# Second weights of a mixture of experts loaded from ScalarE's DMA queue instead of SyncE's

## The diff under test

SyncE's four loads of second weights in the last step (`second_weights`) are taken out. ScalarE issues the same four blocks (`first_weights`) after the exponentials of heads 0, 1, 5 and 9 of that step, beside the four that it issued already after heads 3, 7, 11 and 15. GpSimd computes the deviations of the last sequence one expert tile sooner.

```diff
             def last_step(b, s):
 
-                second_weights(slice(0, 2), b * H)
                 store_weighed(b - 1)
                 add_maxima(b, s, 2)
-                second_weights(slice(2, 4), b * H)
                 load_few(b - 1)
                 add_maxima(b, s, 3)
-                second_weights(slice(4, 6), b * H)
                 store_inverse(b - 1)
-                second_weights(slice(6, 8), b * H)
                 first_tiles()
                 load_weighed(b - 1)
...
-            def second_weights(es, scored):
-
-                sp.wait_ge(s2_full, scored)
-                sp.dma_start(w2[:, es, :, :], w2v[:, es, :, :]).then_inc(ld_w2, 16)
...
                     if held.attend:
                         exponents(b, h)
-                    if g == 3 and isinstance(b, int) and b == NB - 1:
-                        freed_weights(q)
+                    if isinstance(b, int) and b == NB - 1:
+                        if g == 3:
+                            freed_weights(q)
+                        elif h in (0, 1, 5, 9):
+                            first_weights((0, 1, 5, 9).index(h))
...
+            def first_weights(j):
+
+                es = slice(2 * j, 2 * j + 2)
+                act.wait_ge(s2_full, (NB - 1) * H)
+                act.dma_start(w2[:, es, :, :], w2_in.rearrange("p (e c d) -> p e c d", e=NE, c=FC)[:, es, :, :]).then_inc(ld_w2, 16)
...
             def finish_attention(n):
 
-                if n == 7:
+                if n == 6:
                     deviation_rows(last)
                 elif n == 11:
                     send(last - 1, 1 - s, 0)
```

## The program it belongs to

```python
x = x + attn(layernorm(x))        # softmax(q k^T / sqrt(144)) v, 16 heads, then Wo
xn = layernorm(x)
scores = xn @ gate_w + gate_b
topv, topi = top_k(scores, 2)
gates = softmax(topv)
for e in range(24):
    h = gelu(xn @ w1[e] + b1[e])  # 128 -> 512
    y = h @ w2[e] + b2[e]         # 512 -> 128
    out = out + cw[:, e:e + 1] * y  # cw holds the gates
x = x + out
```

## Where the time went without the edit

| | |
|---|---|
| time, median of 3 runs | 576.74 us (575.67 to 577.53) |
| the profiled execution's own time | 576.37 us |
| its span in the profile | 574.5 us |
| TensorE matmul busy | 524.7 us (91%) |
| VectorE busy | 381.7 us (66%) |
| GpSimd busy | 339.8 us (59%) |
| ScalarE busy | 335.6 us (58%) |
| SyncE's queue (q1) | 63.73 MB, 38.3% of the engines' span |
| ScalarE's queue (q10) | 2.10 MB, 1.2% |
| TensorE's share of the chain that ended last | 66% |
| transfers' share of that chain | 10% |

### One profiled run, no edit

The page is one execution under the profiler, slowest core; times in us unless marked ns, Lnnn a source line. Parts: engine busy times, 40 slices in busy tenths (PEclk is TensorE's granted clock), DMA queues, the critical chain, the costliest instruction groups (busy, mean ns, idle before and its releaser), DMA issues.

```text
span 574.5 us, 16855 instructions
## 1 busy us (share of the span) xinstructions
PE 524.7 (91%) x4372; PEld 397.4 (69%) x4373; DVE 381.7 (66%) x1181; ACT 335.6 (58%) x877; POOL 339.8 (59%) x616
## 2 busy tenths in 40 slices
PE   8799989999999999999999878868999998999975
PEld 5565556666666666666667548857899998999942
DVE  7597788778778877788787635544555554555516
ACT  2236767777677767777676645433355554555634
POOL 6646555777777776777775525555355544565520
PEclk9799999999999999999999989798799998999997
DMA  7435666556555655555544673221122221222047
GB/s 232 131 123 157 177 197 186 150 152 180 155 157 162 173 163 152 154 176 166 157 148 126 202 228 90 57 64 37 39 74 68 56 57 45 64 62 61 2 149 292
DMA packets 64977, 74.95 MB, mean 130 GB/s; under 512 B 13666, under 2 KB 50283, under 8 KB 64800
## 3 DMA queue, kind: packets, MB, share of 16 engines
q1 hardware_dynamic: 58976, 63.73, 38.3%
q0 software_dynamic: 4864, 8.54, 4.4%
q10 hardware_dynamic: 1088, 2.10, 1.2%
HBM read 50.96 MB, written 24.54 MB: 131 GB/s over the span
## 4 chain that ended last, share of the span: by engine, by line
PE 66%; DMA 10%; DVE 6%; SPq 5%; issue 4%; another core or an unknown queue 3%; ACT 2%; POOL 1%; ACTq 0%; DVEq 0%; POOLq 0%
PE s L970 13%; PE s L978 13%; PE s L668 9%; PE pv L706 8%; PE s L694 5%; DMA w<-mrow 3%; PE pm L694 2%; PE pb L731 2%; DVE mx L1200 2%; DMA few<-weighed_out 2%; SPq L461 2%; PE pb L747 2%; PE pb L732 2%; DMA w<-parts_out 1%
## 5 line engine op out<-in xcount | busy, mean ns | idle before, releaser
L1200 DVE TENSOR_REDUCE mx<-s 128x2 f32<-128x512 f32 x256 | 171.3, 684 | 60.8 <-PE s L668 55.1
L1175 ACT ACTIVATE pr<-s,wts 128x128 f32<-128x128 f32 x352 | 100.2, 368 | 96.8 <-PE s L970 77.2
L1914 POOL DMA_INDIRECT results<-pr,ridx x88 | 95.0, 1080 | 87.9 <-DVE pr L1375 54.2
L1019 ACT ACTIVATE pr<-s 128x512 f32<-128x512 f32 x176 | 101.6, 592 | 45.1 <-PE s L694 41.0
L978 PE MATMUL s<-w,pr 128*128 x704 | 98.5, 285 | 10.4 <-ACT pr L1175 8.0
L668 PE MATMUL s<-w 72*128 72x256 bf16 x512 | 99.2, 275 | 4.2 <-DVE mx L1200 2.3
L978 PEld LDWEIGHTS s<-w,pr 128*128 128x128 f32 x704 | 90.4, 201 | 11.7 <-issue 11.7
L1802 POOL DMA_INDIRECT dispatched<-pay,pos x64 | 66.1, 1033 | 32.8 <-DVE pos L1348 22.4
L706 PE MATMUL pv<-pr,vm 128*32 128x256 f32 x1024 | 69.0, 387 | 3.9 <-ACT pr L1019 3.9
L1019 ACT ACTIVATE pr<-pm 128x512 f32<-128x512 f32 x80 | 47.5, 593 | 42.1 <-PE pm L694 36.2
L668 PEld LDWEIGHTS s<-w 72*128 72x128 bf16 x512 | 38.8, 99 | 47.3 <-DVE mx L1200 20.5
(11 more groups left out here) (238 smaller groups left out, 875.5 us busy)
## 6 DMA issues: line engine op xcount, KB each, us to landing
w<-in_w SPq DMA_DIRECT2D x20, 512.0 KB, 4.6
w<-parts_out SPq DMA_DIRECT2D x32, 288.0 KB
w<-parts_out SPq DMA_DIRECT2D x96, 96.0 KB
parts_out<-qkp SPq DMA_DIRECT2D x16, 384.0 KB
tin<-dispatched SPq DMA_DIRECT2D x88, 66.0 KB
weighed_out<-weighed_sb SPq DMA_DIRECT2D x16, 256.0 KB
w<-results SPq DMA_DIRECT2D x6, 512.0 KB, 7.5
outT<-weighed_out SPq DMA_DIRECT2D x16, 128.0 KB
```

The source lines that it names most:

```text
L1019: nc.scalar.activation(pr[h // NG % 2][:, h % NG, :, :], score_banks[score_bank(h)][:, :, :], ACT.Exp, scale=SCALE).then_inc(exp_done, 1)
L1175: last = nc.scalar.activation(hT[t.pair][:, c, :], hps[t.pair][:, :, :].rearrange("p a s -> p (a s)")[:, c * P:(c + 1) * P], ACT.Gelu, bia ...
L1200: nc.vector.tensor_reduce(mx[j % 2][:, g, :], s1[h % 2][:, :, :], AX.X, ALU.max).then_inc(max_done, 1)
L1914: nc.gpsimd.indirect_dma_start(results, bass.IndirectOffsetOnAxis(ap=ridx[t.slot][:, 0:1], axis=0), yo[t.slot], None, bounds_check=TOPK * ...
```

## Measured

New time over old: 1.0054, so slower.

Over 42 runs of each, the changed kernel takes 577.35 us in the median and the kernel before 574.86 us: a ratio of 1.0054, with a 95% interval of 1.0033 to 1.0076. The change makes the kernel slower by 0.54%, about 3.1 us (0.0054 x 574.86). The ratio compares fast runs alone, without those more than 1.5% above the fastest of the same kernel, so it is not the quotient of the two medians (1.0043).

A forecast was written before the change was run, and what follows sets the result against it. The last attention step was taken as bound by head 8's maxima transfer, then ScalarE's waits before its last two exponentials. Savings of 0.7 and 1.3 us less 0.5 us charged gave minus 1.5 us: 575.2 us, range 571.8 to 578.2.

The forecast's parts named there:

- The transfer of head 8's maxima (mrow) no longer behind blocks on its own queue: Last attention step, second pass of scores: most of TensorE's 0.84 us idle ahead of head 8 saved, 0.7 us.
- The engines freer at the step's end: End of the last attention step: earlier requests free the DMA engines, saving 1.3 us of TensorE's 3.88 us wait.
- ScalarE's four issues: Last attention step: four more transfers issued by ScalarE, about 0.4 us each, mostly in idle time; 0.5 us charged.
- The deviations a tile sooner: Deviations of the last sequence: priced at zero, as ScalarE's normalising of the last rows had no idle time ahead.
- The way to the other side: Last step: three blocks at once press on store and maxima, issues precede exponentials; plus 2 us, 578.7 us; slower: 0.21.

## Afterwards

### Why the prediction was wrong

**The main cause.** The prediction summed up to 1.5 us less, and the kernel takes 3.1 us more. The change asks for the second weights earlier, not only on another queue. SyncE's queue had kept the second and third block behind its small transfers simply because it issues in order; ScalarE, whose queue holds none of these transfers, issues four blocks of 512 KB within 3.9 us (317.28 to 321.19 us). The 256 KB store of weighed values, issued in the middle of them, took 7.78 us instead of 4.44 until the load that waits for it was issued, and the scores of head 8, which wait for maxima sent right behind the store, came 1.4 us later. The maxima of head 12 are sent only after that load; TensorE waits 0.89 us for them, where it did not wait before. The sum had no term for the store. The step lost 2.44 us by head 13 (16.41 instead of 13.97 us from the last maxima issued ahead of it) and 2.80 us by the first matmul of an expert tile; measured were 0.54%, 3.1 us.

With the weights moved alone the kernel was 0.93% slower (0.56 to 1.29), and with the same queue but the second to fourth of these blocks asked for later 0.23% (-0.08 to 0.54), with the store back at 4.73 us. With all blocks left on SyncE's queue, but three of them asked for ahead of the store, it was 0.52% slower (0.18 to 0.87), so the loss does not need the other queue.

**The transfer of head 8's maxima (mrow) no longer behind blocks on its own queue: 0.7 us counted as saved.** This step failed. The prediction itself said that no byte goes away and that the engines are shared, and then counted only the queue in which a transfer stands. What the runs follow is how many blocks are asked for around it, on either queue. From the issue of these maxima to the scores that wait for them it took 4.32 us before, with three blocks asked for up to 1 us behind the issue, two of them on SyncE's queue. With three, all on ScalarE's queue, it took 4.29 us, so that leaving the queue saved 0.03 us; with the change's four it took 5.69 us. TensorE's idle time for these maxima went from 0.84 to 2.22 us instead of to 0.14. The Trainium skill says in "DMA: Bandwidth & Descriptors", section "Issuing engines are not separate DMA queues", that transfers issued by the scalar, sync and gpsimd engines run on the same 16 DMA engines and interleave. The trace agrees: with all the weights on ScalarE's queue and none on SyncE's ahead of it, the store still held the chain of waits for 7.76 us, and the DMA share stood at 0.99 to 1.04 from 320 to 326 us.

**The engines freer at the step's end: 1.3 us of TensorE's last wait of 3.88 us counted as saved.** This step failed too. The engines were freer (a DMA share of 0.55 instead of 0.77 from 330 to 342 us), but TensorE's wait at the end of the step was 3.89 us, as before. ScalarE stood 2.92 us and then 1.61 us ahead of the last two exponentials, where it had been 2.91 and 1.61 us. The profile ends the first of these waits with a matmul of scores and the second with a queue that it can't name; fewer transfers shortened neither.

**ScalarE's four issues: a cost of 0.5 us.** Not resolved: 0.5 us is 0.09%. With the same four issues at later heads the kernel was 0.23% slower than before (-0.08 to 0.54), and the scores of head 8 came 8.68 us after the last maxima issued ahead of the step, instead of 8.71.

**The deviations a tile sooner: zero.** Held as far as the runs resolve: moved alone they give a ratio of 1.0008 (0.9971 to 1.0045).

**The way to the other side.** The prediction named what happened: three blocks at once pressing on the store and the maxima, with a step longer by 2 us and a time of 578.7 us. The step is 2.4 to 2.8 us longer; that ScalarE's issues delay its exponentials, the other half of this rival, no run shows. The absolute times say less: they started from 576.74 us, the median of three runs, where 42 runs give 574.86 us. It is by this high start, and by luck, that 577.35 us lies within the 571.8 to 578.2 us of a forecast that went the other way. The rival had the smaller chance because the sum went by the position of a transfer in its queue and not by the times of the requests, which the traces of before could have given: the second block was issued at 324.47 us, after the store at 323.24.

**What stays open.** The number of early blocks is not the whole of it. With four blocks on ScalarE's queue around it the store took 7.78 us until its dependent was issued, with three on SyncE's queue ahead of it and the fourth on ScalarE's right behind 6.43 us; how the engines share between two queues was not isolated. Nor does each ratio follow its trace: with two blocks on SyncE's own queue ahead of the store and the third right behind the maxima, as many early blocks as in the change, the ratio was 1.0000 (0.9971 to 1.0029), though in the one profiled execution the scores of head 8 came 0.85 us later than before.

### What to carry to other kernels

Moving a bulk load to another engine's queue also moves the moment at which it is asked for. Here an in-order queue that mixes bulk with small transfers worked as a throttle; before taking one away, list from the timeline which small, waited-for transfers are issued while the bulk would be in flight, and ask for the bulk behind them. Where executions of one kernel differ by more than the effect, compare distances from a mark inside the trace, and leave the verdict to many runs.

### What the runs showed of the hardware

A 256 KB store that needed 4.4 to 4.7 us until its dependent was issued, with two loads of 512 KB asked for ahead of it, needed 6.5 us with one more in flight on another queue and 7.8 to 8.0 us with two. A transfer of maxima of 6 KB held the chain of waits for 5.72 us with three blocks ahead of it in its own queue and one on ScalarE's, and for 4.28 us before. From the issue of such a transfer to the matmul that waited for it, it took 4.23 to 4.32 us with two or three blocks around it and 5.14 to 5.77 us with four, whichever queue the blocks were on.

At the end of the step ScalarE stands still ahead of its last two exponentials, in the kernel before and in the changed one twice, the second time until a queue that the profile can't name released it. Over the eight traces these waits add up to 4.08 to 4.54 us, and they did not follow the load: 4.53 us with a DMA share of 0.55 from 330 to 342 us (the changed kernel), 4.14 us with 0.80 (the same blocks asked for later). VectorE stood 3.78 us before and 3.74 us after ahead of the same instruction, with the DMA share at 0.94 and 0.54 around it (336 to 338 us), and 2.90 to 4.66 us in the six other traces.
